# The phase stage's sums over heads on TensorE, tanh in the projections, biases by shares in the tail

## The diff under test

In the projections ScalarE takes tanh of a chunk's widths, gate and angles in place and the absolute value of the angles, one chunk behind; VectorE makes the window exponents two chunks behind, and GpSimd the gated values. In the phase stage VectorE makes four products per turn (before: two, and GpSimd the other two), TensorE adds up the terms and the heads by 16 matmuls with the identity, VectorE turns both sums with three operations (before: six) and no longer scales the keys, which GpSimd now does. TensorE also sums the windows, with ten matmuls, and runs matmuls whose result nobody reads (`spin`). In the tail the 32 bias matmuls and the splitting are gone; per chunk TensorE transposes the shares, ScalarE copies them, one float32 matmul multiplies them by the block-diagonal biases `b2_d`, and VectorE adds the residual to that (before: ScalarE copied the residual). In the tail VectorE's sums come later among its steps. In recall and routing three pairs of steps change their order (`turn_x` and `rank_rows`, `copy_x` and `root`, `biases` and `turn_combs`). `turn_w` and `turn_p` are made at the start of the projections. Removed lines of the phase stage, which stand in the listing above, are left out.

```diff
+def tanh_widths(S, N, c):
+
+    tiles = slice(c * CH, c * CH + CH)
+    N(S.width[:, tiles, :], S.proj[:, tiles, AO:ST].rearrange("p b (h f) -> p b h f", f=HP)[:, :, :, P], ACT.Tanh, scale=0.5)
+    return N(S.gate[:, tiles], S.proj[:, tiles, GT], ACT.Tanh, scale=0.5)
+
+
+def tanh_angles(S, N, c):
+
+    tiles = slice(c * CH, c * CH + CH)
+    return N(S.proj[:, tiles, AO:CT], S.proj[:, tiles, AO:CT], ACT.Tanh)
+
+
+def size_angles(S, N, c):
+
+    tiles = slice(c * CH, c * CH + CH)
+    return N(S.cosn[:, tiles, :], S.proj[:, tiles, AO:CT], ACT.Abs)
+
+
+def exponents(S, V, st, c):
+
+    tiles = slice(c * CH, c * CH + CH)
+    w = S.width[:, tiles, :]
+    wv = w.rearrange("p b h -> p (b h)")
+    st.do(V.tensor_scalar(S.gate[:, tiles], S.gate[:, tiles], 0.5, 0.5, ALU.mult, ALU.add))
+    st.mark("gate")
+    st.do(V.tensor_scalar(w, w, 1.1, None, ALU.add))
+    st.do(V.tensor_tensor(w, w, w, ALU.mult))
+    st.do(V.tensor_scalar(w, w, 1e-6, None, ALU.add))
+    st.do(V.reciprocal(wv, wv))
+    st.do(V.tensor_tensor(S.wexp[:, c * CH * NH:(c + 1) * CH * NH, :], bc(wv.unsqueeze(2), [128, CH * NH, NW]),
+                          bc(S.nhd2[:, :].unsqueeze(1), [128, CH * NH, NW]), ALU.mult))
+
+
...
+            def constants():
+                for k in range(2):
+                    for w in range(NW):
+                        V.tensor_scalar(S.turn_w[:, k, w, :], S.ident[:, :], S.dcs[:, k, w:w + 1], None, ALU.mult)
+                    V.tensor_copy(S.turn_p[:, k, k, :], S.pcs[:, 0, :])
+                V.tensor_scalar(S.turn_p[:, 0, 1, :], S.pcs[:, 1, :], -1.0, None, ALU.mult)
+                V.tensor_copy(S.turn_p[:, 1, 0, :], S.pcs[:, 1, :])
...
+                if c >= 2:
+                    width_st.start(dve, c - 2)
+                    dve.wait_ge(widths_tanhed, c - 1)
+                    exponents(S, V, width_st, c - 2)
+                    width_st.end()
...
+                if c >= 2:
+                    width_st.after(pool, "gate", c - 2)
+                    gate_values(nc, S, c - 2)
...
+                if before:
+                    act.wait_ge(proj_added, 2 * c)
+                    tanh_widths(S, N, c - 1).then_inc(widths_tanhed, 1)
+                    act.wait_ge(widths_tanhed, c)
+                    tanh_angles(S, N, c - 1).then_inc(angles_tanhed, 1)
+                    act.wait_ge(angles_tanhed, c)
+                    size_angles(S, N, c - 1)
...
+        sum_bank = lambda i: S.ps[i % 2]
+        along_bank = lambda k: S.ps[2 + k]
+        gate_bank = S.ps[4]
+        spin_bank = S.ps[5]
+        two = lambda i: slice(i * T2, i * T2 + T2)
+        hop = lambda ap: ap.rearrange("p b (h f) -> p b h f", f=P)
+        hop_in = lambda ap: ap.rearrange("p b (h f) -> p b h f", f=HP)[:, :, :, 0:P]
+        weight = lambda k, tiles: bc(along[:, k, :].rearrange("p (b h) -> p b h", h=NH)[:, tiles, :].unsqueeze(3),
+                                     [128, tiles.stop - tiles.start, NH, P])
 
         @block.vector
         def _(dve):
             V = nc.vector
             pre.start(dve)
             do = pre.do
+            exponents(S, V, pre, NCH - 2)
+            pre.mark("gate 6")
+            dve.wait_ge(widths_tanhed, 1)
+            exponents(S, V, pre, NCH - 1)
             pre.mark("exponents")
+            dve.wait_ge(gates_summed, 1)
+            do(V.tensor_scalar(kscale[:, :], gate_bank[:, 0:B], 1.0, float(P), ALU.max, ALU.mult))
             pre.mark("gate sum")
             dve.wait_ge(exped, 1)
+            do(V.reduce_sum(wsum[:, :], S.wexp[:, :, :], AX.X))
             do(V.tensor_scalar(wsum[:, :], wsum[:, :], 1e-6, None, ALU.add))
             do(V.reciprocal(wsum[:, :], wsum[:, :]))
             do(V.tensor_scalar(wsum[:, :], wsum[:, :], 1.0 / (NH * P ** 0.5), None, ALU.mult))
+            dve.wait_ge(windows_summed, 1)
             for k in range(2):
+                pre.done(V.tensor_tensor(along[:, k, :], along_bank(k)[:, 0:B * NH], wsum[:, :], ALU.mult))
+            pre.done(V.scalar_tensor_tensor(along[:, 2, :], along_bank(1)[:, 0:B * NH], -1.0, wsum[:, :], ALU.mult, ALU.mult))
+            pre.mark("weights")
             pre.wait()
+
+            def multiply(i):
+                dve.wait_ge(sined, i + 1)
+                if i >= 2:
+                    dve.wait_ge(summed, i - 1)
+                for term, k in ((1, 2), (2, 0)):
+                    V.tensor_tensor(hop(terms[:, i % 2, term]), hop(sinn[:, two(i), :]), weight(k, two(i)), ALU.mult).then_inc(made, 1)
+                dve.wait_ge(cosed, i + 1)
+                for term, k in ((0, 0), (3, 1)):
+                    V.tensor_tensor(hop(terms[:, i % 2, term]), hop_in(S.cosn[:, two(i), AO:ST]), weight(k, two(i)), ALU.mult
+                                    ).then_inc(made, 1)
+
+            def turn(i):
+                dve.wait_ge(summed, i + 1)
+                if i >= 1:
+                    dve.wait_ge(rows_made, i)
                 for k in range(2):
+                    V.tensor_tensor(rot[:, k, :, :, :], sum_bank(i)[:, :].rearrange("p (a b f) -> p a b f", a=2, f=P),
+                                    bc(S.turn_p[:, k, :, :].unsqueeze(2), [128, 2, T2, P]), ALU.mult).then_inc(turned, 1)
+                dve.wait_ge(turned, 2 * (i + 1))
+                V.tensor_tensor(S.qk_rows[:, two(i), 0:2 * P].rearrange("p b (k f) -> p k b f", f=P), rot[:, :, 0, :, :],
+                                rot[:, :, 1, :, :], ALU.add).then_inc(rows_made, 1)
+
+            multiply(0)
+            for i in range(1, NT):
+                multiply(i)
+                turn(i - 1)
+            turn(NT - 1)
 
         @block.gpsimd
         def _(pool):
             G = nc.gpsimd
+            G.memset(power[:, :], -0.5).then_inc(powered, 1)
+            pre.after(pool, "gate 6")
+            gate_values(nc, S, NCH - 2)
+            pre.after(pool, "exponents")
+            gate_values(nc, S, NCH - 1)
+            pool.wait_ge(powered, 1)
             pre.after(pool, "gate sum")
+            G.tensor_tensor(kscale[:, :], kscale[:, :], power[:, :], ALU.pow).then_inc(powered, 1)
+            pool.wait_ge(powered, 2)
+            for i in range(NT):
+                pool.wait_ge(keyed, 2 * (i + 1))
+                G.tensor_tensor(S.qk_rows[:, two(i), 2 * P:4 * P], S.qk_rows[:, two(i), 2 * P:4 * P],
+                                bc(kscale[:, two(i)].unsqueeze(2), [128, T2, 2 * P]), ALU.mult)
 
         @block.tensor
         def _(pe):
+            M = nc.tensor.matmul
+
+            def spin(n):
+
+                for _ in range(n):
+                    M(spin_bank.rearrange("p (k t) -> p k t", t=T), S.ones_bf[:, :],
+                      bc(S.ones_bf[:, :].unsqueeze(1), [128, CH, T]), start=True, stop=True)
+
+            spin(6)
+            pre.after(pe, "exponents")
+            M(gate_bank[:, 0:B], S.triC[:, :], S.gate[:, :], start=True, stop=True).then_inc(gates_summed, 1)
+            spin(4)
+            pe.wait_ge(exped, 1)
+            for k in range(2):
+                for w in range(NW):
+                    last = M(along_bank(k)[:, 0:B * NH], S.turn_w[:, k, w, :], S.wexp[:, :, w], start=(w == 0), stop=(w == NW - 1))
+            last.then_inc(windows_summed, 1)
+            spin(6)
+            for i in range(NT):
+                out = sum_bank(i).rearrange("p (a b f) -> p a b f", a=2, f=P)
+                pe.wait_ge(made, 4 * i + 3)
+                if i >= 2:
+                    pe.wait_ge(turned, 2 * (i - 1))
+                for a in range(2):
+                    if a == 1:
+                        pe.wait_ge(made, 4 * i + 4)
+                    n = 0
+                    for term in ((1, 0), (2, 3))[a]:
+                        for h in range(NH):
+                            last = M(out[:, a], S.ident[:, :], hop(terms[:, i % 2, term])[:, :, h, :], start=(n == 0),
+                                     stop=(n == 2 * NH - 1))
+                            n += 1
+                last.then_inc(summed, 1)
 
         @block.scalar
         def _(act):
             N = nc.scalar.activation
+            tanh_widths(S, N, NCH - 1).then_inc(widths_tanhed, 1)
+            act.wait_ge(widths_tanhed, 1)
+            tanh_angles(S, N, NCH - 1).then_inc(angled, 1)
             pre.after(act, "exponents")
+            N(S.wexp[:, :, :], S.wexp[:, :, :], ACT.Exp).then_inc(exped, 1)
+            act.wait_ge(angled, 1)
+            size_angles(S, N, NCH - 1).then_inc(angled, 1)
+            act.wait_ge(angled, 2)
+            for i in range(NT):
+                N(hop(sinn[:, two(i), :]), hop_in(S.proj[:, two(i), AO:ST]), ACT.Sin, scale=PI_BELOW).then_inc(sined, 1)
+                N(hop_in(S.cosn[:, two(i), AO:ST]), hop_in(S.cosn[:, two(i), AO:ST]), ACT.Sin, scale=-PI_BELOW,
+                  bias=S.half_pi[:, 0:1]).then_inc(cosed, 1)
+                N(S.qk_rows[:, two(i), 3 * P:4 * P], S.proj[:, two(i), KY:CT], ACT.Sin, scale=PI_BELOW).then_inc(keyed, 1)
```

(149 more changed lines are left out.)

76 lines of the change are left out of this document (12 added, 64 removed).

## The program it belongs to

```python
# memory attention, H = 4 heads, P = 32 angles, 5 windows
center = jnp.tanh(ao[..., :P]) * PI
width = jax.nn.sigmoid(ao[..., -1:]) * 2 + 0.1
weights = jnp.exp(-0.5 * deltas ** 2 / (width ** 2 + 1e-06))
off_ph = center[:, :, :, None, :] + deltas[..., None] * 0.1
oc, os_ = (jnp.cos(off_ph), jnp.sin(off_ph))
qc = (pce * oc - pse * os_); qs = (pse * oc + pce * os_)
...
ws = (retrieved * weights[..., None]).sum(axis=3)
head_out = ws / (weights.sum(axis=3, keepdims=True) + 1e-06)
mh_out = head_out.mean(axis=2)
key_ph = jnp.tanh(x @ cpe_w + cpe_b) * PI
gate = jax.nn.sigmoid(gelu(x @ sg_w1 + sg_b1) @ sg_w2 + sg_b2)
st_ph = jnp.tanh(gelu(storage_in @ ksk_w1 + ksk_b1) @ ksk_w2 + ksk_b2) * PI
...
# last experts: out = h + sum over the two best e of share_e * (gelu(x W1_e + b1_e) W2_e + b2_e)
```

## Where the time went without the edit

| | |
|---|---|
| time, median of 3 runs | 704.32 us (703.94 to 705.39) |
| the profiled execution: time, span | 703.52 us, 701.8 us |
| TensorE busy | 466.5 us (66%) |
| VectorE busy | 500.2 us (71%) |
| ScalarE busy | 239.2 us (34%) |
| GpSimd busy | 241.9 us (34%) |
| projections | to 118 us of the span |
| phase stage | 118 to 194 us, its turns 135.3 to 194 us |
| tail | 573 to 699 us |

### Its profile

The page is one execution under the profiler, slowest core; times in us unless marked ns, Lnnn a source line. Parts: engine busy times, 40 slices in busy tenths (PEclk is TensorE's granted clock), DMA queues, the critical chain, the costliest instruction groups (busy, mean ns, idle before and its releaser), DMA issues. The chain is left out here.

```text
span 701.8 us, 11982 instructions
## 1 busy us (share of the span) xinstructions
PE 466.5 (66%) x4157; PEld 336.5 (48%) x4157; DVE 500.2 (71%) x1692; ACT 239.2 (34%) x453; POOL 241.9 (34%) x324
## 2 busy tenths in 40 slices
PE   1687996000067574422599979676867669999997
PEld 0467675000055463311478964244434435777676
DVE  7796334799946778887468982689889644666766
ACT  1222333930034232120134430445445435444440
POOL 3110330786400074767056627775640000000000
PEclk9999998555567677655589998789799879999998
DMA  5450000000099000000056631110000000000000
GB/s 181 81 221 35 1 1 1 0 0 0 0 173 191 2 27 17 26 24 26 2 122 149 144 71 26 27 26 16 17 17 1 2 1 1 8 8 16 9 8 15
DMA packets 62617, 29.78 MB, mean 42 GB/s; under 512 B 48379, under 2 KB 59419, under 8 KB 61918
## 3 DMA queue, kind: packets, MB, share of 16 engines
q1 hardware_dynamic: 58462, 24.83, 15.0%
q0 software_dynamic: 4096, 4.20, 2.3%
HBM read 17.47 MB, written 11.54 MB: 41 GB/s over the span
## 5 line engine op out<-in xcount | busy, mean ns | idle before, releaser
L1263 POOL DMA_INDIRECT slot_x<-qk_rows,slot_u x64 | 62.4, 975 | 87.5 <-DVE slot_u L1188 68.9
L1828 POOL DMA_INDIRECT yg<-slot_y,slot_u x64 | 62.5, 977 | 28.4 <-issue 18.8
L2224 PE MATMUL banks<-w,hid 128*128 128x64 f32 x512 | 65.1, 281 | 0.0
L2224 PEld LDWEIGHTS banks<-w,hid 128*128 128x128 f32 x512 | 60.7, 195 | 7.2 <-issue 7.2
L2112 DVE TENSOR_TENSOR parts<-banks,share 128x512 f32<-128x512 f32 x32 | 34.4, 1074 | 36.3 <-PE banks L2224 36.3
L1276 PE MATMUL banks<-ident,qk_rows 128*128 128x128 f32 x32 | 6.0, 318 | 74.7 <-PEq L815 74.5
L2284 ACT ACTIVATE hid<-banks,b 128x512 f32<-128x512 f32 x64 | 40.3, 684 | 34.8 <-PE banks L2215 34.8
L1657 POOL COPY w1e<-w 64x128 f32 x128 | 37.5, 293 | 40.2 <-issue 18.5
L1276 PEld LDWEIGHTS banks<-ident,qk_rows 128*128 128x128 f32 x32 | 4.1, 165 | 75.4 <-issue 74.8
L1632 DVE TENSOR_SCALAR hidT<-banks,b1T 128x128 f32<-128x128 f32 x128 | 36.1, 343 | 4.5 <-PE banks L1541 3.3
L2215 PE MATMUL banks<-x4T,w 64*128 64x512 f32 x128 | 35.9, 640 | 0.2 <-ACT hid L2284 0.2
(11 more groups left out here) (388 smaller groups left out, 1246.7 us busy)
## 6 DMA issues: line engine op xcount, KB each, us to landing
slot_x<-zeros SPq DMA_DIRECT2D x4, 1024.0 KB, 9.0
w<-in_w SPq DMA_DIRECT2D x2, 2048.0 KB, 14.0
xs<-slot_x SPq DMA_DIRECT2D x32, 128.0 KB, 2.5
slot_y<-ys SPq DMA_DIRECT2D x32, 128.0 KB, 2.0
x_bc<-in_x SPq DMA_DIRECT2D x1, 1536.0 KB, 10.0
slot_x<-qk_rows,slot_u POOLq DMA_INDIRECT x64, 2.2
yg<-slot_y,slot_u POOLq DMA_INDIRECT x64, 2.5
out_h<-acc SPq DMA_DIRECT2D x8, 128.0 KB, 2.0
```

The costliest lines, as they stand in the source:

```text
L1263: nc.gpsimd.indirect_dma_start(A["slot_x"], bass.IndirectOffsetOnAxis(ap=S.slot_u[:, j, b:b + 1], axis=0), S.xn[:, b, :], None).then_inc(s ...
L1828: nc.gpsimd.indirect_dma_start(yg[:, j, b, :], None, A["slot_y"], bass.IndirectOffsetOnAxis(ap=S.slot_u[:, j, b:b + 1], axis=0)).then_inc( ...
L2224: last = M(y_bank(k)[:, D * e:D * e + D], hid[:, r, e, T * k:T * k + T], S.w2_1[:, e, :], start=False, stop=(e == E1 - 1))
```

## Measured

New time over old: 0.9352, so faster.

The changed kernel takes 658.32 us (median of 4 runs, 655.97 to 661.92), against 704.13 us for the kernel before (4 runs). The ratio is 0.9352, with a 95% interval of 0.9300 to 0.9403: 6.5% faster, 45.8 us by the medians. The profiled execution of the changed kernel took 661.92 us, the longest of the four; its span is 660.2 us, against 701.8 us.

A forecast was written before the change was run, and what follows sets the result against it. The prediction took VectorE, slowed by GpSimd, as the limit in the phase stage's turns and TensorE in the tail. It summed 20 + 8 + 2 + 3 to 4 to about 33 us less, giving 671 us, range 661 to 685.

The forecast's parts named there:

- 20 us from the turns: Phase stage: four turns, with VectorE and TensorE overlapping, take about 38 us in place of 58.7, 20 us less.
- 8 us from an earlier beginning: Phase stage: most of the tanh work and half the exponents move into the projections, so turns begin about 8 us earlier.
- some interference: Turns of the phase stage: GpSimd still interfering costs 3 us, counted within the about 38 us.
- about 4 us at the lower clock: Turns of the phase stage: about 4 us for the lower clock until TensorE's steady work raises it.
- TensorE's 7 us: Turns: 16 float32 matmuls of 256 columns add up the heads, some 7 us a turn at full clock, 14 at half.
- The feared way to a slower kernel: Clock stays 0.50 through the turns, scaling and new waits cost 15 us more, kernel ends at 708 us; slower: chance 0.03.
- The clock's 2 us: Recall and routing, the stage after the phase stage: it finds a faster TensorE clock, 2 us less.
- 10 us less 6 us for the tail: Tail: 32 dropped bias matmuls free 10 us; transposes, bias matmuls and their waits give back about 6 us.
- 1 us for the splitting: End of the experts stage: splitting the biases is no longer done there, 1 us less.

## Afterwards

### Why the prediction was right in direction and short in size

Forecast were 671 us and a range of 661 to 685; measured were 658.3 us. The kernel became faster by 46 us, where 33 had been forecast.

**The main cause: the phase stage.** It went from 76.0 to 47.9 us, 28 of the 41.6 us between the two profiled spans. Put alone into the old kernel, the new projections and phase stage shortened it from 76.0 to 48.5 us and the kernel to 679.0 us, beside 702.4. The forecast had 20 us from the turns and 8 us from an earlier beginning, together 28.
- The turns were forecast at 38 us in place of 58.7, as about 7 us a turn with TensorE and VectorE side by side, some interference and about 4 us at the lower clock. They took 37.6 us. A turn repeats every 6.91 us, of which VectorE is busy 6.55, and the clock was at the lower level for the first 5.5 us of the sums. TensorE's 7 us does not follow from the row that was named for it: four matmuls of 164 columns in 1.38 us would give 8.6 us for sixteen of 256 columns, by proportion. Measured are 6.9 us, so the figure was right and its derivation was not.
- The turns begin 10.0 us after the stage's start in place of 16.8, 6.8 us earlier; 8 had been forecast. The tanh and the exponents, taken into the projections, cost about 1 us there: that stage alone took 50.0 us before and 50.9 after (51.6 with the phase part alone), and TensorE is busy for 46 us of it either way. The front, shorter by 0.6 us in this trace, hides most of it in the table.
- The feared way to a slower kernel, a clock of 0.50 through all the turns, did not come: it averaged 0.91 over them. (The 708 us named for it is not the sum of its own terms either: four turns of 14 us in place of 7, less about 2 us already counted for the lower clock, and 15 us more are some 712 us.)
- That the two engines' interference was a large part of the old turns is shown by letting VectorE alone do the old work: the phase stage fell from 76.0 to 67.7 us although VectorE took over all of GpSimd's sums. So about 8 us of the 28 were to be had by taking GpSimd out; the rest comes from TensorE's sums, the shorter turning and the earlier beginning, which were not separated further on the chip; nor were the matmuls that nobody reads tried with and without. The Trainium skill, in "GPSIMD Engine Reference", section 1, Specifications, lists GpSimd's SBUF interfaces as shared with VectorE, with contention for VectorE instructions that have two SBUF inputs. The traces agree: such an operation of 1024 elements takes 1.22 us alone and up to 2.94 beside GpSimd.

**The step that failed: recall and routing.** The sum had 2 us for it, from a faster TensorE clock at its entry, and nothing for the three pairs of steps that change their order. The stage went from 156.6 to 144.0 us, 12.6 us.
- The three orders alone, put into the old kernel, gave a stage of 143.8 us and a kernel of 692.2 us beside 702.4. Issuing a chunk's bias matmul ahead of the transpose two chunks later made 9.1 us of that when tried alone (kernel 695.0 us), 8.4 us in the full change: it broke a circle in which TensorE's transpose waited for VectorE's combination, and VectorE's addition for the bias matmul that stood behind the transpose, 3.46 us a chunk against 1.7. With the whole change but for the orders the kernel took 672.7 us, near the 671 forecast, and the stage 156.4 us.
- The circle could be read beforehand: the old trace shows TensorE waiting 1.72 us and VectorE 1.91 us in each chunk, each for the other. What failed was to price three moved pairs of steps at nothing without looking up their lines.
- The clock's 2 us did not come. With the new phase stage and the old orders, recall up to its last loop took 133.7 us, against 132.3 (and 131.5 where the kernel before had the bias matmul alone moved). The granted clock is 1.00 in the last sums of the phase stage, but TensorE is then idle for about 2.3 us, while VectorE turns them, and in the first 3 us of recall it is 0.50, as before. The Trainium skill, in "TensorE: Matmul & The Clock Gate", part 1, describes this: throttled is the default state, activity releases it and idleness brings it back. The trace agrees, with 1.00 before and 0.50 after those 2.3 us.

**The tail and the splitting.** The forecast worked out 10 us less 6 us for the tail and 1 us for the splitting, 5 us, and put 3 to 4 into its sum. In the trace of the changed kernel they are 2.1 and 1.4 us; with the tail's part alone in the old kernel they are 3.3 and 1.5 us, and that kernel took 698.6 us beside 703.2. There a chunk became 0.50 us shorter, 4.0 us in eight, as the 10 less 6 had it. Right within what the runs can tell.

**What stays open.** The terms add up to 28.1 + 12.6 + 1.4 + 2.1 = 44.2 us, less 0.3 in the front and projections: 43.9, against 45.8 by the medians. The grouped attention, whose code did not change, took 153.2 us before, 155.5 us after, and 150.3 to 154.9 us in the traces of five experiments. The unchanged tail took 128.3 us before and in one of the four experiments that keep it, and 131.4 to 131.8 us in the other three. Such a spread between equal code hides differences of one to three microseconds, the tail's own gain among them. Part of it goes together with the granted clock. The grouped attention as one window, before and after:

```profile
420.33:573.44 153.11, 111.14 (x1565) 62.90 (x1565) 109.72 (x307) 64.63 (x108) 68.74 (x70) 0.85 0.07 15
```

```profile
378.52:533.96 155.44, 116.07 (x1565) 65.60 (x1565) 109.80 (x307) 64.60 (x108) 69.90 (x70) 0.80 0.08 15
```

TensorE makes the same 1565 instructions in 5 us more at 0.80 than at 0.85, and with the phase part alone, at 0.87, the stage took 150.4 us; but with the bias matmul alone moved it took 153.3 us at 0.81. Why the clock differs between these executions no run says.

### What to carry to other kernels

In a diff with one large part and a few moved lines, look up the moved lines in the timeline too: two engines that wait for each other in the same loop, each time for 1.7 to 1.9 us, are a circle that a change of issue order can break, worth 8 to 9 us here for two lines. Where two engines share a job and both show longer operations than each has alone, price the job on one of them by itself before moving anything else: here that alone gave 8 of the 28 us. Adding up over free dimensions by matmuls with the identity is worthwhile when TensorE stands idle and the other engines are the limit, provided its time per turn stays near theirs (here 6.9 us beside VectorE's 6.55); in this kernel that step was measured together with others, not alone.

### What the hardware showed that was not expected

Beside GpSimd a short VectorE operation can be stretched to the length of GpSimd's. The timeline of the kernel before, where GpSimd begins its third turn:

```profile
162.78 0.42 DVE L909 TENSOR_TENSOR r_s<-t_s,pcs 128x256 f32<-128x256 f32 x1
...
163.28 2.15 POOL L851 TENSOR_TENSOR t_s<-cosn,along 128x1024 f32<-128x1024 f32 x1 [7.67 <-DVE r_s L909]
163.58 2.13 DVE L912 TENSOR_TENSOR qk_rows<-r_s 128x256 f32<-128x256 f32 x1
165.39 2.09 POOL L852 TENSOR_TENSOR t_s<-sinn,along 128x1024 f32<-128x1024 f32 x1
165.63 2.13 DVE L915 TENSOR_TENSOR qk_rows<-cosn,kscale 128x256 f32<-128x256 f32 x1
```

An operation of 256 elements goes from 0.42 to 2.13 us, five times its length, and ends 0.28 us behind the GpSimd operation beside it. The same for operations of 1024 and 512 elements, in the first turn:

```profile
135.31 2.95 POOL L851 TENSOR_TENSOR t_s<-cosn,along 128x1024 f32<-128x1024 f32 x1 [3.86 <-DVE along L889]
136.41 2.94 DVE L852 TENSOR_TENSOR t_c<-sinn,along 128x1024 f32<-128x1024 f32 x1
...
142.23 2.73 DVE L854 TENSOR_TENSOR t_c<-t_c 128x512 f32<-128x512 f32 x1
```

Alone they take 1.22 and 0.69 us. So what is added is much the same for all three lengths, 1.7, 1.7 and 2.0 us. The cost of sharing is so far from proportional: it falls hardest on the short operations.

The granted clock did not outlast the border between two stages: from 1.00 to 0.50 over about 2.3 us without a matmul (TensorE's last sum ended at 164.3 us, its next instruction began at 166.65). Inside the phase stage it was 0.50 for the first 5.5 us of the sums after 4.5 us of waiting, although the matmuls nobody reads (1.48 us of them) had run just ahead of that wait:

```profile
127.70 1.48 PE L1000 MATMUL banks<-ones_bf 128*128 128x512 bf16 x6
...
133.69 26.49 PE L1024 MATMUL banks<-terms,ident 128*128 128x256 f32 x109 [4.50 <-DVE terms L956]
```
